# Attention: the last four turns written out after the loop, without work for turns 16 and 17

## What was changed

The loops of TensorE, VectorE and SyncE run 3 laps instead of 4, and the loop of ScalarE 15 turns instead of 16. Behind each stands the rest, written out with constants: four turns on TensorE, VectorE and SyncE, one on ScalarE. In the written-out turns all that belongs to turn 16 or 17 is left out: the loads, the score units and their maxima, the transposed maxima and their DMA, the first two groups of transposed scores of turn 16 and their exponentials. The counts that SyncE waits for at the end are those of four turns a slot. GpSimd's loop is as before.

```diff
--- before.py
+++ after.py
@@ -838,6 +838,7 @@
     HQ = HEADS // 4
     TURNS = batches * HQ
     SLOTS = 4
+    LAPS = TURNS // SLOTS
     NB = seq // P
     GROUPS = [(kb, c) for c in range(2) for kb in range(4 * c + 4)]
     DIAG = [g for g, (kb, c) in enumerate(GROUPS) if kb // 4 == c]
@@ -885,13 +886,12 @@
             def load(slot, turn):
                 b, hq = turn // HQ, turn % HQ
                 if isinstance(turn, int):
-                    b = b % batches
 
                     def rows(d, base):
                         return d[base + hq * 64:base + hq * 64 + 64, b * seq:(b + 1) * seq]
                     v_src = v_tok[b * seq:(b + 1) * seq, hq * 64:(hq + 1) * 64]
                 else:
-                    b = b % batches
+
                     def rows(d, base):
                         return d[bass.ds(hq * 64 + base, 64), bass.ds(b * seq, seq)]
                     v_src = v_tok[bass.ds(b * seq, seq), bass.ds(hq * 64, 64)]
@@ -919,17 +919,23 @@
             tops(0, 0)
             for slot in range(2, SLOTS):
                 sp.wait_ge(set_up[slot], 3)
-            with sp.Fori(0, TURNS // SLOTS, 1) as lap:
-                for par in range(SLOTS):
-                    turn = lap * SLOTS + par
+            def next_turns(turn, par):
+
+                if not isinstance(turn, int) or turn + 2 < TURNS:
                     sp.wait_ge(o_ready, O_READY0 + turn * 2 - 2)
                     load((par + 2) % SLOTS, turn + 2)
+                if not isinstance(turn, int) or turn + 1 < TURNS:
                     tops((par + 1) % SLOTS, turn + 1)
+
+            with sp.Fori(0, LAPS - 1, 1) as lap:
+                for par in range(SLOTS):
+                    next_turns(lap * SLOTS + par, par)
+            for par in range(SLOTS):
+                next_turns((LAPS - 1) * SLOTS + par, par)
             for slot in range(SLOTS):
-                loads = (TURNS + 2 - slot + SLOTS - 1) // SLOTS
-                sp.wait_ge(qk_in[slot], 144 * loads)
-                sp.wait_ge(v_in[slot], 64 * loads)
-                sp.wait_ge(top_in[slot], 16 * ((TURNS + 1 - slot + SLOTS - 1) // SLOTS))
+                sp.wait_ge(qk_in[slot], 144 * LAPS)
+                sp.wait_ge(v_in[slot], 64 * LAPS)
+                sp.wait_ge(top_in[slot], 16 * LAPS)
 
         @block.gpsimd
         def _(pool):
@@ -1019,35 +1025,47 @@
             for g in range(AHEAD):
                 for pr in range(2):
                     st_unit(0, g, pr, 0)
-            with pe.Fori(0, TURNS // SLOTS, 1) as lap:
+
+            def steps(lap, par):
+                turn = lap * SLOTS + par
+
+                has_one = not isinstance(turn, int) or turn + 1 < TURNS
+                has_two = not isinstance(turn, int) or turn + 2 < TURNS
+                one, two = (par + 1) % SLOTS, (par + 2) % SLOTS
+                pe.wait_ge(v_in[par], lap * 64 + 64)
+                for g in range(NG):
+                    first = g == NG - EARLY
+                    if g < NG - EARLY:
+                        todo = [(one, PER * (g + EARLY) + i, turn + 1) for i in range(PER)] if has_one else []
+                    else:
+                        todo = [(two, PER * (g + EARLY - NG) + i, turn + 2) for i in range(PER)] if has_two else []
+                    if first and has_two:
+                        pe.wait_ge(qk_in[two], (lap + (par + 2) // SLOTS) * 144 + 144)
+                    ahead = (par, g + AHEAD, turn) if g + AHEAD < NG else (one, g + AHEAD - NG, turn + 1)
+                    scores = g + AHEAD < NG or has_one
+                    if g + AHEAD == NG and has_one:
+                        pe.wait_ge(top_in[one], (lap + (par + 1) // SLOTS) * 16 + 16)
+                    for pr in range(2):
+                        if todo and not first:
+                            s_unit(*todo[pr])
+                        if scores:
+                            st_unit(ahead[0], ahead[1], pr, ahead[2])
+                    if first and has_one:
+                        top_unit(one, turn + 1)
+                    if first and todo:
+                        s_unit(*todo[0])
+                        s_unit(*todo[1])
+                    if todo:
+                        s_unit(*todo[2])
+                    pv(par, g, turn)
+                    if todo:
+                        s_unit(*todo[3])
+
+            with pe.Fori(0, LAPS - 1, 1) as lap:
                 for par in range(SLOTS):
-                    turn = lap * SLOTS + par
-                    one, two = (par + 1) % SLOTS, (par + 2) % SLOTS
-                    pe.wait_ge(v_in[par], lap * 64 + 64)
-                    for g in range(NG):
-                        if g < NG - EARLY:
-                            todo = [(one, PER * (g + EARLY) + i, turn + 1) for i in range(PER)]
-                        else:
-                            todo = [(two, PER * (g + EARLY - NG) + i, turn + 2) for i in range(PER)]
-                        first = g == NG - EARLY
-                        if first:
-                            pe.wait_ge(qk_in[two], (lap + (par + 2) // SLOTS) * 144 + 144)
-                        ahead = (par, g + AHEAD, turn) if g + AHEAD < NG else (one, g + AHEAD - NG, turn + 1)
-                        if g + AHEAD == NG:
-                            pe.wait_ge(top_in[one], (lap + (par + 1) // SLOTS) * 16 + 16)
-                        if not first:
-                            s_unit(*todo[0])
-                        st_unit(ahead[0], ahead[1], 0, ahead[2])
-                        if not first:
-                            s_unit(*todo[1])
-                        st_unit(ahead[0], ahead[1], 1, ahead[2])
-                        if first:
-                            top_unit(one, turn + 1)
-                            s_unit(*todo[0])
-                            s_unit(*todo[1])
-                        s_unit(*todo[2])
-                        pv(par, g, turn)
-                        s_unit(*todo[3])
+                    steps(lap, par)
+            for par in range(SLOTS):
+                steps(LAPS - 1, par)
 
         @block.scalar
         def _(act):
@@ -1068,15 +1086,19 @@
             act.sem_inc(o_kept, O_KEPT0)
             for g in range(AHEAD):
                 exps(g, 0)
-            with act.Fori(0, TURNS, 1) as turn:
+            def steps(turn):
                 for g in range(NG):
                     if g + AHEAD < NG:
                         exps(g + AHEAD, turn)
-                    else:
+                    elif not isinstance(turn, int):
                         exps(g + AHEAD - NG, turn + 1)
                     if GROUPS[g] == (3, 0):
                         keep(0, turn)
                 keep(1, turn)
+
+            with act.Fori(0, TURNS - 1, 1) as turn:
+                steps(turn)
+            steps(TURNS - 1)
 
         @block.vector
         def _(dve):
@@ -1113,12 +1135,19 @@
             maxima(0, 0, range(NU))
             negate(0, 0, None)
             maxima(1, 1, range(PER * EARLY))
-            with dve.Fori(0, TURNS // SLOTS, 1) as lap:
-                for par in range(SLOTS):
-                    turn = lap * SLOTS + par
+            def next_maxima(lap, par):
+                turn = lap * SLOTS + par
+                if not isinstance(turn, int) or turn + 1 < TURNS:
                     maxima((par + 1) % 2, turn + 1, range(PER * EARLY, NU))
                     negate((par + 1) % 2, turn + 1, (top_in[par], lap * 16 + 16))
+                if not isinstance(turn, int) or turn + 2 < TURNS:
                     maxima(par % 2, turn + 2, range(PER * EARLY))
+
+            with dve.Fori(0, LAPS - 1, 1) as lap:
+                for par in range(SLOTS):
+                    next_maxima(lap, par)
+            for par in range(SLOTS):
+                next_maxima(LAPS - 1, par)
 
 
 EXPERTS = 8
```

## The computation

```python
q = (x @ wq).reshape(b, s, H, hd)
k = (x @ wk).reshape(b, s, H, hd)
v = (x @ wv).reshape(b, s, H, hd)
scores = jnp.einsum('bqhd,bkhd->bhqk', q, k) / np.sqrt(hd).astype(np.float32)
causal = jnp.tril(jnp.ones((s, s), bool))
scores = jnp.where(causal, scores, jnp.finfo(scores.dtype).min)
attn = jax.nn.softmax(scores, axis=-1)
o = jnp.einsum('bhqk,bkhd->bqhd', attn, v).reshape(b, s, d)
```

## Baseline

| what | value |
|---|---|
| time, median of 3 runs | 3651.72 us (3645.89 to 3653.27) |
| time of the profiled execution | 3650.17 us |
| its span in the profile | 3648.4 us |
| TensorE matmul (PE) busy | 3411.0 us, 93% |
| TensorE weight load (PEld) busy | 2050.8 us, 56% |
| VectorE (DVE) busy | 1380.2 us, 38% |
| ScalarE (ACT) busy | 1728.9 us, 47% |
| GpSimd (POOL) busy | 324.9 us, 9% |

### Profiler output for the unedited kernel

One profiled execution on the slowest core, in us unless ns is written; L12 is line 12 of the kernel. 1 busy time (PEld: TensorE's weight loads), 2 busy tenths in 40 slices (PEclk: granted clock), 3 DMA queues, 4 the chain that ended last, 5 costly groups with the idle time before them and its releaser, 6 DMA issues. The chain is left out here.

```text
span 3648.4 us, 54400 instructions
## 1 busy us (share of the span) xinstructions
PE 3411.0 (93%) x19977; PEld 2050.8 (56%) x19977; DVE 1380.2 (38%) x3243; ACT 1728.9 (47%) x2457; POOL 324.9 (9%) x412
## 2 busy tenths in 40 slices
PE   5999999999999999999999999378979999988997
PEld 3555555555555555555555555267845555557886
DVE  3221222222221122222122221335468778776565
ACT  4454444444444454445445444235526556554433
POOL 0010000010100000100000100150011111112211
PEclk9999999999999999999999999699969999999998
DMA  7000000100000100000100000483344434442212
GB/s 265 13 28 13 18 18 12 41 30 24 30 18 12 41 29 24 29 14 16 37 17 29 24 18 1 130 307 111 106 74 63 61 49 59 60 106 76 66 60 78
DMA packets 196141, 201.51 MB, mean 55 GB/s; under 512 B 87216, under 2 KB 164944, under 8 KB 194896
## 3 DMA queue, kind: packets, MB, share of 16 engines
q1 hardware_dynamic: 187600, 173.21, 18.2%
q0 software_dynamic: 8320, 25.17, 2.1%
HBM read 124.66 MB, written 73.40 MB: 54 GB/s over the span
## 5 line engine op out<-in xcount | busy, mean ns | idle before, releaser
L585 ACT ACTIVATE probs<-f_ps 128x1024 f32<-128x1024 f32 x1024 | 979.3, 1024 | 1099.7 <-PE f_ps L460 1099.7
L472 PE MATMUL acc<-probs,nat 128*64 128x512 f32 x4096 | 963.3, 602 | 0.0
L472 PEld LDWEIGHTS acc<-probs,nat 128*64 128x64 f32 x4096 | 259.8, 136 | 497.9 <-issue 388.0
L460 PE MATMUL f_ps<-uv_high 64*128 64x512 f32 x2048 | 443.8, 430 | 0.0
L1060 ACT ACTIVATE att_probs<-att_st 128x1024 f32<-128x1024 f32 (+3 forms) x388 | 297.5, 812 | 267.5 <-PE att_st L989 267.2
L460 PE MATMUL f_ps<-uv_low,uv_high 64*128 64x512 f32 x2048 | 403.9, 391 | 0.0
L460 PE MATMUL f_ps<-uv_high,uv_low 64*128 64x512 f32 x2048 | 401.6, 388 | 0.0
L972 PE MATMUL att_s<-att_k_stack,att_q_stack 96*128 96x512 f32 x836 | 301.1, 410 | 40.3 <-DMA att_q_stack<-qk_low 22.1
L1095 DVE CUSTOM_DVE_ANT_0 att_unused<-att_s,att_mask 128x128 bf16<-128x128 f32 (+3 forms) x554 | 254.5, 484 | 93.2 <-PE att_s L972 89.2
L637 DVE TENSOR_TENSOR total<-misc,total 128x512 f32<-128x512 f32 x125 | 86.4, 692 | 511.0 <-PE misc L490 511.0
L616 DVE TENSOR_SCALAR proj<-misc 128x512 f32<-128x512 f32 x128 | 88.5, 691 | 471.1 <-PE misc L502 471.1
(11 more groups left out here) (241 smaller groups left out, 4383.7 us busy)
## 6 DMA issues: line engine op xcount, KB each, us to landing
w<-packed_factors SPq DMA_DIRECT2D x64, 512.0 KB, 3.8
sorted_rows<-zeros SPq DMA_DIRECT2D x72, 128.0 KB, 1.9
moe_rows<-sorted_rows SPq DMA_DIRECT2D x72, 128.0 KB, 2.0
sorted_out<-moe_res SPq DMA_DIRECT2D x72, 128.0 KB, 1.7
att_k_stack<-qk_high SPq DMA_DIRECT2D x36, 256.0 KB, 5.7
att_q_stack<-qk_high SPq DMA_DIRECT2D x72, 128.0 KB, 5.5
packed_factors<-factor_records SPq DMA_DIRECT2D x8, 1024.0 KB, 8.2
qk_high<-qkv_high SPq DMA_DIRECT2D x8, 1024.0 KB, 5.3
```

The lines of the kernel that those rows point to most:

```text
L460: last = nc.tensor.matmul(f_ps[:, RUN_OF[s][1], h, :], mine[part, kind, part_rows], other[part, 1 - kind, cols], start=(n == 0), stop=(n = ...
L472: last = nc.tensor.matmul(acc[h * R:(h + 1) * R, :], nat[par][:, kind, blk, h * R:(h + 1) * R], probs[:, n % 2, i, h, :], start=(blk == 0) ...
L585: nc.scalar.activation(probs[:, n % 2, i, :, :], f_ps[:, i, :, :], ACT.Sigmoid).then_inc(probs_ready, 1)
```

## Forecast, written ahead of the run

The prediction took TensorE to bound the kernel where the change acts. Its three terms, minus 9.5, minus 3 and minus 7.5 us, summed to minus 20 us, giving 3632 us, range 3623 to 3643.

## On the chip

New time over old: 0.9937, so faster.

The time fell from 3650.76 us to 3627.51 us (medians of four runs each); the ratio is 0.9937, 95% interval 0.9925 to 0.9948, which is 19 to 27 us.

The account below looks back on a forecast made before the run.

Parts of the forecast that it names:

- the last turn: Last turn of the attention: loses all 48 score units, then runs at ScalarE's pace, 21 us instead of 30.7, minus 9.5 us.
- the way back: Return to the loop's start: each costs 8.7 us, two of three remain, most of the third vanishes, minus 7.5 us.
- Turn 14: Its last five groups, about 11 us, lose 20 score units, with exponentials and hand-offs as floor: minus 3 us.
- The way to the slower side: Written-out turns: TensorE waits for new code once per turn, four waits of 8.7 us, 3665 us; chance of slower 0.03.
- The stage behind: Stage after the attention: waits for its own weight loads, so it just starts earlier.

## Looking back

### Why the prediction was right, and where a step of it was wrong

The prediction was 3632 us, 20 us less than the 3651.72 us known then; measured were 3627.51 us, 23 us less than the 3650.76 us before. Each of its three terms was there and near its size. Two of them, the last turn and the way back, rested on a wrong reading of which engine sets the pace. The attention runs 16 turns, counted from 0, in 4 laps of 4 turns; a turn ends with ScalarE's second copy of its output.

**The main cause** has two parts, read from the ends of the turns. The score matmuls for two turns that do not exist, which TensorE made in the last two turns, cost 12.4 us: put back into the changed kernel, with their maxima and nothing else, they made turn 14 go from 27.77 to 30.73 us and turn 15 from 20.28 to 29.74, and the kernel took 3640.94 us. One way back to the loop's start cost 8.55 us, the time by which the turn behind the third lap's end was longer before (39.28 against 30.73 us): with the last lap written out on TensorE and VectorE and all the superfluous work kept, the kernel took 0.9972 (0.9961 to 0.9983) of its time before, and the two copies of the output around the third lap's end came 9.70 us apart instead of 18.13.

**Turn 14.** Forecast was minus 3 us for 20 score units less in its last five groups, with the exponentials and hand-offs as the floor. Measured: 30.76 to 27.77 us, minus 2.99, so the size was right. The floor was not reached: in the 8.82 us from 3188.74 ScalarE was busy for 6.35 and waited three times for TensorE's transposed scores (0.87, 0.58 and 1.01 us), while TensorE waited once for ScalarE (0.29 us). No run varied ScalarE's work in these groups.

**The last turn.** Forecast was 21 us, from all 18.4 us of a turn's exponentials, two copies and some hand-offs, since ScalarE was to set the pace. Measured 20.28 us: the size was close, the reason was not, and that the two nearly met is luck. (The forecast's own terms add up to 21.1 us and a gain of 9.6; it went on with 9.5.) ScalarE was busy for only 14.88 of the 19.69 us between the last copies of the two turns, because the exponentials of a turn's first two groups are made in the turn before, and TensorE for 19.07. With half the columns of the last turn's exponentials left out, ScalarE fell to 8.93 us and the turn by only 1.57 us, to 18.71. What fell away was TensorE's own work, and TensorE's transposed scores and value products are what remains, with some 1.6 us of waiting for ScalarE around the groups that lie wholly below the diagonal. The sum of the exponentials, taken as a floor, counted two groups too many, and TensorE's work, not hand-offs, filled the rest.

**The way back.** Forecast was minus 7.5 us of a lap end that costs 8.7, read as TensorE's wait. The size was a little low: 8.55 us went. (The forecast measured only the third way back; the turns behind the first two lap ends took 38.91 and 38.67 us against some 30.7, so those cost about 8 us each.) The step that failed is the reading of one engine. In the profile of before TensorE stood 5.53 us with nothing to wait for, and VectorE seemed to wait for TensorE. With TensorE alone written out the kernel took 1.0007 (0.9998 to 1.0016) of its time: TensorE went on for one more group, and then waited 3.96 us for VectorE, which stood 4.77 us of its own. With VectorE alone written out it was 1.0003 (0.9994 to 1.0013), and TensorE's wait of 6.06 us stayed. The two waits overlap, and only taking away both gave the time back. SyncE's loop still went back in that run and cost nothing there.

Why a way back costs this much is less sure. That it is tied to the loop and not to new code is shown: with all laps written out, both lap ends left went (16.9 us in the traces) and the kernel took 3613.14 us. That the wait is for instructions to be brought in is argued, with support from the traces. The DMA view of the stretch from 3107 to 3116 us has these rows (queue, packets, MB, share), first before, then after:

```profile
q8 instruction: 2, 0.03, 1.8%
q14 instruction: 3, 0.02, 1.3%
```

```profile
q14 instruction: 1, 0.01, 0.8%
```

Five packets of instructions came at the way back, one where the code runs on, and the loads of a turn's queries, keys and values are on the same engines there. The packets go with the engine that goes back. In the 10 us from 3108 us the profile counts:

| last lap written out on | packets of q8 | packets of q14 |
|---|---|---|
| no engine (the kernel before) | 2 | 3 |
| TensorE alone | 0 | 3 |
| VectorE alone | 2 | 1 |
| TensorE and VectorE | 0 | 1 |

So q8 follows TensorE's way back and q14 VectorE's; each row is one trace. That the packets end the wait is not shown: in stretches of 0.25 us, q8's two packets lie at 3111.0 and 3114.5 in the kernel before, and TensorE went on at 3114.34. How much of the wait the loads on the same engines make up is open too, as no run left them out alone.

The Trainium skill, page "Advanced Engine Details and Errata", section "Control Flow Timing", gives a compare-and-branch about 108 ns; by that alone a lap's end would cost, as an estimate, a tenth of a microsecond, and 5.53 us were measured, so the jump itself is not the bulk. The Trainium skill, page "Advanced Engine Details and Errata", section "ISA Cache", has cache lines of 16 KB; the packets of queue q8 agree in the size (2.62 MB in 160 packets are 16.4 KB each), those of q14 do not (0.50 MB in 61 are 8.2 KB each), and no run here shows which lines were held.

The rest of the 8.55 us, some 3 us, is the slower work right behind the gap: 47 matmuls in 10 us at a mean granted clock of 0.66, where the changed kernel does 62 at 1.00. In the 6 us from 3112 the clock, the third figure from the end of the row, was 0.50, the 1.2 GHz level:

```profile
3112.00:3118.00 6.00, 3.67 (x15) 1.89 (x15) 1.82 (x4) 1.19 (x2) 0.64 (x1) 0.50 0.26 26
```

It was 1.00 from 3106 to 3109, before TensorE stood, and 1.00 again from 3123. The Trainium skill, page "TensorE: Matmul & The Clock Gate", section "What's actually happening", says that the throttled clock is the default and activity releases it; the trace agrees: the clock fell in the 5.53 us of idling and came back while TensorE worked.

**The way to the slower side**, that each written-out turn would wait for its code, did not come: TensorE had no "issue" gap (idle time in which it waited for nothing that the profile shows) in the written-out turns, neither in the last lap of the changed kernel nor anywhere in the attention with all laps written out.

**The stage behind** just starts earlier, as forecast: its first matmul came 7.07 us behind the attention's last before and 7.36 us after, and waited both times for the same weights (`ao_w_low`).

### What to carry to other kernels

Work ahead that is made for steps beyond the end costs time on the engine that bounds the stage (here 12.4 us for 68 score matmuls), and can be cut where the last steps are written out; price it by that engine's own work, not by the next engine's total. When a gap recurs at the end of a loop's lap, compare one repeat with it and without it, and look for a second engine that goes back at the same time: the profile names only the one that came last, and an edit to one engine alone may show nothing (here 1.0007 and 1.0003, against 0.9972 with both).

### What was not expected of the hardware

VectorE's own wait at a way back, 4.77 us, was hidden in the profile of before behind TensorE's 5.53 us; it came to light when TensorE's was taken away. ScalarE goes back at every turn, with a short body, and shows no such wait. In the changed kernel its first exponentials behind a way back come right behind the last copy ahead of it, with no idle time:

```profile
3138.50 0.60 ACT L1083 ACTIVATE o_raw<-att_o 128x512 f32 x1
3138.98 1.10 ACT L1078 ACTIVATE att_probs<-att_st 128x512 f32<-128x512 f32 x2
```

The length of a loop's body was not varied in a run, so whether that is the reason is open.
